# Causal attention scored twice in 32x64 tiles, and both causal stages written out

## The edit

The scores of an item are computed twice, both times by matmuls of 32 rows x 64 columns (eight tiles of the array: four heads by row group, two groups of heads by column half). The first pass has queries on partitions and serves only the maxima. They are turned by one 32x32-block transpose, and four DMAs put their negatives into a spare row of `qT`, opposite a row of ones in the keys. The second pass has keys on partitions, so the exponentials are written where the values' product reads them, with no transpose behind them. The masks are added by small bfloat16 matmuls. `q_blk`, `vj` and their DMAs are gone; ScalarE writes `v_blk` and the keys. Buffers are four deep; the front of layer 0 uses one PSUM bank in turn; the points of the lines are projected (4 numbers a head and side) instead of their coordinates (6). Both causal stages are written out for all 32 items in place of the loop; the later stages keep it. The constants' loads and the setup of the masks are not shown.

```diff
...
-UNITS = ((7,), (6,), (5,), (4,), (3, 2), (1, 0))
-NU = len(UNITS)
+QC = 64
+NC = T // QC
+DEPTH = 4
...
-        v_blk = sb("v_blk", [P, 2, R, DH, NC, G])
-        negmax = sb("negmax", [P, NC, G])
-        probs = sb("probs", [P, 2, G, T])
-        pT = sb("pT", [P, 2, G, NC, NC * W])
+        qT = sb("qT", [P, DEPTH, G, T])
+        kT = sb("kT", [P, DEPTH, G, T])
+        v_blk = sb("v_blk", [P, DEPTH, NC, R, 2, W])
+        negmax = sb("negmax", [P, R, 2, NC])
...
+        def causal_pipeline(eng, step, layer):
+
+            def on_at(i):
+                return lambda s: 0 <= i - s < NB
+            for i in range(-1, NB + 6):
+                step(i, i % DEPTH, on_at(i))
+
+        def key_chunk(jc):
+
+            return T - QC * jc, 2 * R * (T * jc - QC * jc * (jc - 1) // 2)
...
+            def maxima_in(n, m):
+
+                sp.wait_ge(S("ntr"), n + 1)
                 carry(sp)
-
+                for j in range(2):
+                    for half in range(2):
+                        rows = QC * j + W * half
+                        to = qT[ONE:P:W, m, 2 * j:2 * j + 2].rearrange("p k (c h w) -> p (k c) h w", c=NC, h=2)
+                        sp.dma_start(to[:, :, half], negmax_T[rows:rows + W]).then_inc(S("neg"), 16)
...
+            def masks(out, mask, rows, r, j, half):
+
+                mm(out, sel[rows, 32 - 32 * half:96 - 32 * half], mask[rows, half], start=(half == 0), stop=False,
+                   skip_group_check=True, tile_position=(W * r, QC * j))
+
+            def natural_scores(c, n, m):
+
+                if c == 0:
+                    pe.wait_ge(S("q_out"), 2 * n + 2)
+                    pe.wait_ge(S("k_out"), 2 * n + 2)
+                if seen(4 * n + c):
+                    pe.wait_ge(S("max"), 4 * n + c)
+                carry(pe)
+                keys = QC * (c + 1)
+                for half in range(2):
+                    for r in range(R):
+                        for j in range(2):
+                            masks(nat[QC * j:QC * j + QC, r, 0:2 * keys].rearrange("p (k s) -> p k s", k=2)[:, :, QC * c:keys],
+                                  nat_mask, slice(W * r, W * r + W), r, j, half)
+                for k in range(2):
+                    for r in range(R):
+                        for j in range(2):
+                            rows, g = slice(W * r, W * r + W), 2 * j + k
+                            last = mm(nat[QC * j:QC * j + QC, r, keys * k:keys * k + keys],
+                                      qT[rows, m, g, QC * c:QC * c + QC], kT[rows, m, g if layer == 0 else 0, 0:keys],
+                                      start=False, stop=True, skip_group_check=True, tile_position=(W * r, QC * j))
+                last.then_inc(S("nat"), 1)
+
+            def key_scores(jc, rp, n, m):
+
+                if jc == 0 and rp == 0:
+                    pe.wait_ge(S("neg"), 64 * (n + 1))
+                if seen(8 * n + 2 * jc + rp):
+                    pe.wait_ge(S("e"), 8 * n + 2 * jc + rp)
+                carry(pe)
+                qs = key_chunk(jc)[0]
+                for half in range(2):
+                    for r in (2 * rp, 2 * rp + 1):
+                        for j in range(2):
+                            masks(t_ps[QC * j:QC * j + QC, r % 2, 0:2 * qs].rearrange("p (k s) -> p k s", k=2)[:, :, 0:QC],
+                                  key_mask, slice(W * r, W * r + W), r, j, half)
+                for k in range(2):
+                    for r in (2 * rp, 2 * rp + 1):
+                        for j in range(2):
+                            rows, g = slice(W * r, W * r + W), 2 * j + k
+                            last = mm(t_ps[QC * j:QC * j + QC, r % 2, qs * k:qs * k + qs],
+                                      kT[rows, m, g if layer == 0 else 0, QC * jc:QC * jc + QC], qT[rows, m, g, QC * jc:T],
+                                      start=False, stop=True, skip_group_check=True, tile_position=(W * r, QC * j))
+                last.then_inc(S("t"), 1)
+
+            def values(jc, n, m):
+                pe.wait_ge(S("e"), 8 * n + 2 * jc + 2)
+                if jc == 0:
+                    pe.wait_ge(S("v_out"), n + 1)
+
+                    if seen(n):
+                        pe.wait_ge(S("added"), n)
+                qs, p0 = key_chunk(jc)
+                for what in range(2):
+                    for k in range(2):
+                        for r in range(R):
+                            w = ones_blk[:, k] if what else v_blk[:, m, jc, r, k]
+                            at0 = p0 + qs * (2 * r + k)
+                            last = mm(bank6[W * r:W * r + W, T * what + QC * jc:T * what + T], w, pT[:, m % 2, at0:at0 + qs],
+                                      start=(jc == 0 and k == 0 and what == 0), stop=(jc == NC - 1 and k == 1),
+                                      skip_group_check=True, tile_position=(0, W * r))
+                if jc == NC - 1:
                     last.then_inc(S("pv"), 1)
...
+            def step(i, m, on):
+                def do(what, s, *args):
+                    if on(s):
+                        what(*args, base + i - s, (m - s) % DEPTH)
+                if layer == 0:
+                    do(line_points, 1)
+                    do(key_scores, 4, 3, 0)
+                    do(values_of, 1)
+                    do(values, 4, 0)
+                    if on(2):
+                        queries_T(0, base + i - 2, (m - 2) % DEPTH, on(1))
+                    do(key_scores, 4, 3, 1)
+                    do(values, 4, 1)
+                    if on(2):
+                        queries_T(1, base + i - 2, (m - 2) % DEPTH, on(1))
+                    do(key_scores, 3, 0, 0)
+                    do(keys_T, 2, 0)
+                    do(values, 4, 2)
+                    do(keys_T, 2, 1)
+                    do(values, 4, 3)
+                    do(key_scores, 3, 0, 1)
+                    do(natural_scores, 2, 0)
+                    do(tokens_T, 0)
+                    do(key_scores, 3, 1, 0)
+                    do(natural_scores, 2, 1)
+                    if on(4):
+                        project(base + i - 4)
+                    do(key_scores, 3, 1, 1)
+                    do(natural_scores, 2, 2)
+                    do(key_scores, 3, 2, 0)
+                    do(heads, 0)
+                    do(key_scores, 3, 2, 1)
+                    do(natural_scores, 2, 3)
+                else:
+                    do(key_scores, 3, 1, 0)
+                    do(natural_scores, 2, 1)
+                    do(latent, 1)
+                    do(key_scores, 3, 1, 1)
+                    do(natural_scores, 2, 2)
+                    do(key_scores, 3, 2, 0)
+                    do(latent_kv, 1)
+                    do(key_scores, 3, 2, 1)
+                    do(natural_scores, 2, 3)
+                    do(values, 3, 0)
+                    do(key_scores, 3, 3, 0)
+                    do(latent_q, 1, 0)
+                    do(values, 3, 1)
+                    do(key_scores, 3, 3, 1)
+                    do(values, 3, 2)
+                    do(key_scores, 2, 0, 0)
+                    do(values, 3, 3)
+                    do(latent_q, 1, 1)
+                    do(key_scores, 2, 0, 1)
+                    do(tokens_T, 0)
+                    do(natural_scores, 1, 0)
+                    if on(3):
+                        project(base + i - 3)
...
+            def exponentials(jc, rp, n, m):
+                act.wait_ge(S("t"), 8 * n + 2 * jc + rp + 1)
+
+                if seen(n - 1):
+                    act.wait_ge(S("pv"), n - 1)
+                qs, p0 = key_chunk(jc)
+                p0 += 4 * qs * rp
+                nc.scalar.activation(pT[:, m % 2, p0:p0 + 4 * qs].rearrange("p (r s) -> p r s", r=2), t_ps[:, :, 0:2 * qs],
+                                     ACT.Exp).then_inc(S("e"), 1)
+
...
+            def values_out(n, m):
+
+                act.wait_ge(S("v_ps"), n + 1)
+
+                if seen(n - 3):
+                    act.wait_ge(S("pv"), n - 3)
+                for j in range(2):
+                    rows = slice(QC * j, QC * j + QC)
+                    first = v_blk[rows, m, 0, 0, 0, 2 * DH * j:2 * DH * j + 1]
+                    to = bass.AP(first.tensor, first.offset, [list(first.ap[0]), [2 * W, NC * R], [W + DH, 2], [1, DH]])
+                    c0 = 0 if layer == 0 else T
+                    last = copy(to, bank7[rows, c0:c0 + T].rearrange("p (a k d) -> p a k d", k=2, d=DH))
+                last.then_inc(S("v_out"), 1)
...
+            def negmax_of(c, n, m):
+                dve.wait_ge(S("nat"), 4 * n + c + 1)
+                keys = QC * (c + 1)
+                v.tensor_reduce(negmax[:, :, :, c],
+                                nat[:, :, 0:2 * keys].rearrange("p r (k s) -> p r k s", k=2), axis=AX,
+                                op=ALU.max, negate=True).then_inc(S("max"), 1)
+
+            def negmax_rows(n, m):
+                dve.wait_ge(S("max"), 4 * n + 4)
+
+                if seen(n):
```

(195 more changed lines are left out.)

760 lines of the change are left out of this document (285 added, 475 removed).

## The program it belongs to

```python
# x: (32, 256, 128); H = 16 heads of 8, causal
def _L0_attn_ref(x, Wqkv, bqkv, W1p, W2p, plucker_scale, Wout, bout):   # one "line" of 6 per head and token
    ...
    std_logits = jnp.einsum('bhid,bhjd->bhij', q, k) * dh ** (-0.5)
    ...
    logits = std_logits + plucker_bias * plucker_scale[None, :, None, None]
    causal = jnp.triu(jnp.ones((T, T), bool), 1)
    logits = jnp.where(causal[None, None], -jnp.inf, logits)
    attn = jax.nn.softmax(logits, axis=-1)
    out = jnp.einsum('bhij,bhjd->bhid', attn, v)
    ...
def _L1_attn_ref(x, Wc_down, Wq_up, Wkv_up, Wc_proj):                   # 16 query heads, one key and value head
    latent = x @ Wc_down
    q = (latent @ Wq_up).reshape(Bsz, Tlen, N_HEAD, HEAD_DIM)
    ...
    return y @ Wc_proj
...
    xn = _layernorm(x, axis=-1)
    x = x + _L0_attn_ref(xn, ...) + _L0_ffn_ref(xn, ...)
    xn = _layernorm(x, axis=-1)
    x = x + _L1_attn_ref(xn, ...) + _L1_ffn_ref(xn, ...)   # _L1_ffn_ref: two layers of window attention and a gated FFN
```

## Where the time went without the edit

| | |
|---|---|
| time, median of 3 | 3138.33 us |
| the profiled execution | 3133.97 us, span 3132.2 us |
| mean granted TensorE clock | 0.958 of full speed |
| busy, share of the span | PE 90%, PEld 69%, VectorE 71%, ScalarE 56%, GpSimd 41% |
| chain that ended last, by engine | PE 60%, DVE 12%, ACT 9%, DMA 8%, issue 6%, SPq 3% |
| L666 scores, PE, 4096 records | 715.0 us busy |
| L1289 maxima, DVE, 512 | 373.2 us busy |
| L1301 transposes, DVE, 512 | 379.4 us busy |
| L1086 exponentials, ACT, 2048 | 597.5 us busy |
| DMAs `q_blk<-qT`, `v_blk<-vj`, 256 each | median 3.5 us and 1.9 us to landing |

### One profiled run, no edit

The page is one execution under the profiler, slowest core; times in us unless marked ns, Lnnn a source line. Parts: engine busy times, 40 slices in busy tenths (PEclk is TensorE's granted clock), DMA queues, the critical chain, the costliest instruction groups (busy, mean ns, idle before and its releaser), DMA issues.

```text
span 3132.2 us, 90638 instructions
## 1 busy us (share of the span) xinstructions
PE 2833.0 (90%) x33666; PEld 2171.3 (69%) x33666; DVE 2222.3 (71%) x4412; ACT 1749.0 (56%) x4644; POOL 1280.2 (41%) x971
## 2 busy tenths in 40 slices
PE   5999899999879999999879999998897999999799
PEld 4777777777657777777746666665774666666577
DVE  5777777777657777777757777775665777777566
ACT  2444444444435555555457777776335777777633
POOL 4333333333200000000057767764225776776544
PEclk8999999999879999999989999999998999999999
DMA  2111111112122222222121111111232111111133
GB/s 45 36 35 35 36 36 35 35 36 38 30 45 52 50 50 49 52 50 50 34 61 34 38 34 37 35 38 28 76 82 57 34 39 34 37 37 35 29 106 106
DMA packets 485614, 141.52 MB, mean 45 GB/s; under 512 B 351008, under 2 KB 476000, under 8 KB 485536
## 3 DMA queue, kind: packets, MB, share of 16 engines
q1 hardware_dynamic: 468128, 132.08, 19.2%
q10 hardware_dynamic: 17408, 8.39, 0.9%
HBM read 52.04 MB, written 29.36 MB: 26 GB/s over the span
## 4 chain that ended last, share of the span: by engine, by line
PE 60%; DVE 12%; ACT 9%; DMA 8%; issue 6%; SPq 3%; POOL 1%; DVEq 0%; ACTq 0%; POOLq 0%
PE slot L666 13%; PE bank L935 8%; PE bank L685 7%; PE slot L909 5%; ACT wpT L1175 4%; PE slot L895 4%; DMA hs<-h_d 4%; PE slot L923 4%; PE slot L886 4%; DVE inv L1425 3%; ACT probs L1086 3%; DMA q_blk<-qT 3%; DVE pT L1301 2%; PE bank L959 2%; DVE negmax L1289 2%
## 5 line engine op out<-in xcount | busy, mean ns | idle before, releaser
L1086 ACT ACTIVATE probs<-slot,negmax 128x256 f32<-128x256 f32 (+7 forms) x2048 | 597.5, 390 | 648.1 <-DVE negmax L1289 647.9
L666 PE MATMUL slot<-kT,q_blk 128*128 128x256 f32 (+7 forms) x4096 | 715.0, 321 | 0.0
L666 PEld LDWEIGHTS slot<-kT,q_blk 128*128 128x128 f32 x4096 | 582.9, 193 | 35.1 <-issue 2.4
L1289 DVE TENSOR_REDUCE negmax<-slot 128x4 f32<-128x1024 f32 (+7 forms) x512 | 373.2, 749 | 172.8 <-PE slot L666 171.1
L556 POOL TENSOR_TENSOR rot<-rot 128x512 f32<-128x512 f32 x256 | 323.4, 1274 | 346.9 <-DVE rot L1512 339.9
L1301 DVE STREAM_TRANSPOSE pT<-probs 128x1024 f32<-128x1024 f32 (+7 forms) x512 | 379.4, 760 | 21.3 <-ACT probs L1086 21.2
L1169 ACT ACTIVATE wprobs<-slot,wbias,q_rn 128x128 f32<-128x128 f32 x1024 | 371.2, 476 | 4.7 <-DVE wbias L1539 4.7
L935 PE MATMUL bank<-w,hT 128*128 128x512 f32 x512 | 269.0, 630 | 0.9 <-ACT hT L1211 0.9
L1187 ACT ACTIVATE sq<-bank 128x512 f32<-128x512 f32 x256 | 155.5, 609 | 165.7 <-PE bank L935 156.9
L685 PE MATMUL bank<-pT,v_blk 128*32 128x256 f32 (+7 forms) x4096 | 241.3, 311 | 6.1 <-DVE pT L1301 6.1
L1534 DVE TENSOR_REDUCE wnegmax<-slot 128x8 f32<-128x1024 f32 x128 | 155.9, 1218 | 119.6 <-PE slot L886 119.6
(11 more groups left out here) (152 smaller groups left out, 5401.7 us busy)
## 6 DMA issues: line engine op xcount, KB each, us to landing
q_blk<-qT SPq DMA_DIRECT2D x256, 128.0 KB, 3.5
wv<-wv SPq DMA_DIRECT2D x128, 130.0 KB, 2.3
hx<-h_d SPq DMA_DIRECT2D x96, 128.0 KB, 2.4
v_blk<-vj SPq DMA_DIRECT2D x256, 32.0 KB, 1.9
x_d<-res SPq DMA_DIRECT2D x64, 128.0 KB, 1.9
h_d<-hy SPq DMA_DIRECT2D x64, 128.0 KB, 1.8
hs<-h_d SPq DMA_DIRECT2D x96, 64.0 KB
xt<-in_x SPq DMA_DIRECT2D x32, 128.0 KB, 2.1
```

Source lines behind the costliest of these rows:

```text
L666: last = mm(ps[:, g, 0:keys], q_blk[:, par, g, c].rearrange("p r w -> p (r w)"), kT[:, par, g if layer == 0 else 0, 0:keys], start=False, ...
L1086: last = nc.scalar.activation(scores_of(probs[:, u % 2], u, j)[:, g, 0:W * (c + 1)], scores_of(slots[u % 2][:], u, j)[:, g, 0:W * (c + 1)] ...
L1289: last = v.tensor_reduce(negmax[:, c], scores_of(slots[u % 2][:], u, j)[:, :, 0:W * (c + 1)], axis=AX, op=ALU.max, negate=True)
```

## Measured

Change in run time: -3.3%.

The kernel after takes 3033.11 us, the median of 4 runs (3028.52 to 3038.51), beside 3137.9 us for the kernel before on the same chip: a ratio of 0.9666 (95% interval 0.9646 to 0.9687). It is 105 us faster; 223 us had been forecast.

A forecast was written before the change was run, and what follows sets the result against it. TensorE was taken as nearly always busy in both causal stages; 32 steps saving 150 us in layer 0 and 80 us in layer 1, less 10 us of fills, made 220 us: 2915 us, between 2780 and 3060.

The forecast's parts named there:

- The transfer and the transposes come off the path: Causal stages: the q_blk transfer, 4.08 us of a layer 0 step, goes; VectorE loses transposes, about 6 us a step.
- Two passes cost TensorE 8 us a step in place of 10: Causal scores: eight 32x64 tiles side by side, about 3.2 us a pass; with changes of tile shape about 8 us, not 10.
- The forecast's sum: TensorE's work a step after the change: about 19.5 us in layer 0 and 17 us in layer 1.
- The wait of 1 us: Causal steps: single score and front banks make TensorE wait for exponentials and maxima; steps put at 20.5 and 18 us.
- The later stages, taken as unchanged: The window and FFN stages after the causal layers: they stay, with no saving or cost counted.
- The deeper pipelines: Both causal stages: the fills of the two deeper pipelines give some 10 us of the saving back.
- the old steps: Kernel before: a step of about 25 us in layer 0; TensorE gives about 20 us a step in layer 1.
- the loop's turn: Causal stages: goes from the path together with the q_blk transfer; no size of its own given.
- The named way to the slower side: Scores: only column halves overlap, about 19 us of matmul a step, not 10; about 3700 us; chance of slower 0.11.

## Looking back

### Why the forecast was too large

**The outcome and its main cause.** The kernel went from 3137.9 to 3033.1 us, 105 us faster, where 2915 us had been forecast. The gain is layer 0: its stage went from 852.6 to 738.6 us, while TensorE's idle time there fell from 94 to 51 us and its busy time from 759 to 688 us. A step went from 25.6 to 21.2 us. Of these 4.4 us, 1.7 are TensorE's idle time, 2.2 us a step before (42.2 us over 19.5 steps) and 0.5 after (6.6 us over 14.1): the queries' transfer, the maxima and the transposes no longer stand between TensorE's pieces. Another 1.5 are the points of the lines, 2.2 us of TensorE a step before and 0.7 after. The matmuls of the heads, unchanged, took 1.8 us a step before (35.75 us over 19.5 steps) and 1.1 after (15.8 us over 14.1), with the granted clock of the stage up from 0.92 to 0.98; part of the lines' gain may be clock too. Layer 1 gave 22 us, and the setup and the later stages took 31 back. This part is read from the two traces, and no run isolated it.

Groups of the kernel before by shape, 200 to 700 us (busy us, mean ns):

```profile
L720 PE MATMUL bank<-w_qk,xnT 128*128 128x256 f32 x76 | 35.7, 621 | 10.6 <-DVE kT L1415 10.5
...
L727 PE MATMUL bank<-w_lines,xnT 128*128 128x384 f32 x38 | 23.1, 703 | 0.0
...
L728 PE MATMUL bank<-w_lines,xnT 128*128 128x384 f32 x38 | 19.4, 600 | 0.0
```

Groups of the kernel after, 300 to 600 us:

```profile
L767 PE MATMUL bank<-w_qk,xnT 128*128 128x256 f32 x56 | 15.8, 405 | 0.0
...
L773 PE MATMUL bank<-w_p,xnT 128*128 128x128 f32 x56 | 10.0, 300 | 0.0
```

**The transfer and the transposes come off the path: right.** Layer 0 was forecast at 20.5 us a step and took 21.2; of VectorE's 20 us a step it keeps 15 (210.98 us over 14.1 steps). That the step came so near is in part luck: TensorE was to work 19.5 us of it and wait 1, and it works 20.8 (293.4 us over 14.1 steps) and waits 0.5. Without the 0.7 us of the heads, which the forecast did not count, it would work 21.5.

**Two passes cost TensorE 8 us a step in place of 10: wrong, and the step that failed.** In layer 1 the two passes hold TensorE 9.7 us a step on the chain that ended last, 6.1 the second and 3.5 the first. The forecast gave each pass 3.2 us, as if both ran eight tiles together, and was near for the first. Counted alike on both sides, without the time in which other matmuls ran too, the scores went from 10.5 to 9.2 us a step; with that time, from 11.4 to 11.4. So they saved 1.3 us at most where 2 had been forecast. The first pass does run eight tiles together (32 records of 256 columns in 0.87 us), the second does not (16 in 0.87 us): its tile has two banks of PSUM (the memory for TensorE's results), one for each row group, so two of the four row groups go at a time, and the other two wait until the exponentials have emptied the banks. With the first pass left out and its four banks given to the second, the second pass fell from 6.9 to 3.7 us of TensorE a step. The Trainium skill, page "TensorEngine Tiling (Array Packing)", section "Gotcha 1: PSUM Pressure", says that different row tiles cannot use the same PSUM bank at the same time. The trace fits it (a bank for each row group in both passes); no run here put two row groups into one bank.

So layer 1, where TensorE was already busy 96% of the time, went from 20.9 to 19.75 us a step, not to 18. Those 1.75 us, 32 times, are 56 us of the missing 118. The forecast's sum was short there too: it took TensorE's work from 20 to 17 us a step, though its terms give only 2 for layer 1. Measured, it went from 20.1 to 19.6 (405.0 us over 20.1 steps, 416.9 over 21.3). The wait of 1 us that the forecast added was 0.15.

**It is not the number of tiles that a loop names together.** With the first pass ordered in pairs of row groups the kernel took 3057.79 us, some 20 us more than the kernel after and not 130 or more, because pairs in banks of their own overlap. It is also not the masks: without the second pass's 64 mask records a step, the kernel took 3011.39 us, about 26 us less, because the 0.23 us that the chain puts down to a group of masks falls on the next records when the masks go.

**What was left out of the sum.** The later stages, taken as unchanged, cost 23 us more. The change's new constants had moved their buffers (hs from byte 48960 of a partition to 50720), and transfers in the first FFN stage took longer to land: h_d from hres 2.2 us, 1.9 before. With 32 bytes of unused space in front of the buffers it was 1.8 us, the kernel took 3011.99 us, and that stage's items 141.9 us instead of 152.8. The start of the buffers is not shown to be all of it: with the first pass left out and the buffers not moved back, the two FFN stages took 146.5 to 147.5 us. The setup cost 8 us more. The deeper pipelines were to cost 10 us at their ends. A stage less 31 of its steps gives what the ends take: in layer 0 58 us before and 80 after (852.6 less 31 of 25.62, 738.6 less 31 of 21.25), in layer 1 50 and 64, so 36 us more and 26 over the forecast. With 24 us for layer 0's steps (0.75 us longer than forecast) and the 56 of layer 1 that is 137 us; the forecast had also put the old steps 0.4 us too short, 26 us the other way, which leaves about 111 of the 118 explained.

**What the forecast did not price: writing out.** It counted the loop's turn among the things that go, without a price. With both stages looped over four steps for 20 of 32 items the kernel took 3098.23 us; its distance to the kernel before, measured beside it, was 44 us in place of 105. So in this loop the body keeps less than half of the gain.

**The named way to the slower side** (row groups that do not overlap, about 3700 us) did not come: the first pass's 27 ns a record shows that they do.

### What to carry to other kernels

When work is split over row groups, count the banks its result has before counting the tiles: two banks are two row groups at a time, and the pairs stand apart if each must be emptied first. Read the price of a small group of matmuls by leaving it out or by tile, not from its share of the chain: the fill that the chain gives to the first records stays when they go. After adding a constant, look at whether the later stages, whose code is the same, still take the same time, and look at what a loop's turn costs before making its body longer.

### What the runs showed of the hardware

- A loop body of four long steps (some 4500 TensorE records, weight loads included) cost 3.70 us of standstill at a turn, and then slow matmuls, part of the time at the lower clock, about 6 us in all; a body of two shorter steps (some 1200 records) showed nothing of the kind in the kernel before. Whether the length is the reason was not tested.
- With the loaded buffer hs at byte 50720 of a partition instead of 50752, two FFN stages took 152.8 and 151.3 us against 141.9 and 143.3 (first to last item). Two other runs with it at 50720, on the chip of the second figures, took 146.5 to 147.5 us, so something beside the start counts; which buffer's start counts was not tested either. The Trainium skill, page "DMA: Bandwidth & Descriptors", section "How a descriptor splits into AXI transactions", counts from 256-byte boundaries; neither start lies on one, so its rule as it stands does not tell the two apart in the direction measured.
- TensorE with less to do can end later: with the second pass alone in two banks, it was busy 91% of a stretch at a granted clock of 0.78, and the kernel took 3175.77 us; in four banks it was busy 84% (168.4 of 200 us) at 1.00. Ahead of its score groups it waited 50.7 us with nothing shown and 27.3 us for exponentials in 300 us of the former. Why the clock stayed low in one and not in the other was not settled.
